# Score matmuls grouped by row group, value matmuls by half, and a second pair of probability buffers

### Which function is being tuned?

```python
q = rms_norm((x @ Wq).reshape(b, t, H, HD).transpose(0, 2, 1, 3), q_g)
kv = x @ Wkv
k = rms_norm((kv @ Wk).reshape(b, t, H, ROPE).transpose(0, 2, 1, 3), k_g)
v_c = (kv @ Wv).reshape(b, t, H, HD - ROPE).transpose(0, 2, 1, 3)
scores = jnp.einsum('bhtr,bhsr->bhts', q[..., :ROPE], k) / math.sqrt(HD)
scores = jnp.where(causal, -jnp.inf, scores)
probs = jax.nn.softmax(scores, axis=-1)
out_c = jnp.einsum('bhts,bhsd->bhtd', probs, v_c)
```

### What was edited?

In a pass the score matmuls go by row group (all four heads of group 0, then of group 1, and so on) where they went round the four groups. The value matmuls take the eight heads of half 0 first and then those of half 1, where they went by head number. The probabilities alternate between two pairs of buffers from pass to pass; the second pair is the scratch tiles `scr` and `scr2`, so the steps that build the keys also wait for the reads of these.

```diff
+        def pb(par, hf, off=0, w=1024):
+            base = (o_probs + 1024 * hf) if par == 0 else \
+                   (o_scr if hf == 0 else o_scr2)
+            return tl(base + off, w)
...
-            probs_read = [d0, d0]
+            probs_read = {(p_, h_): d0 for p_ in range(2) for h_ in range(2)}
+            pcnt = [0]
...
+                    av_order = ([h for h in range(16) if h % 4 < 2] +
+                                [h for h in range(16) if h % 4 >= 2])
...
+                        par = pcnt[0] % 2
+                        pcnt[0] += 1
                         t_exp = [None, None]
                         lastb = [None] * 4
-                        for h in range(16):
-                            r, j = h % 4, h // 4
+                        for r in range(4):
+                          for j in range(4):
+                            h = 4 * j + r
                             lastb[r] = mm(
                                 setap2(r, 128 * j, 128),
...
-                            te = act(lambda e, hf=hf: e.activation(
-                                probs(hf), ps[:, 1024 * hf:1024 * hf + 1024],
+                            te = act(lambda e, hf=hf, par=par: e.activation(
+                                pb(par, hf), ps[:, 1024 * hf:1024 * hf + 1024],
                                 AF.Exp, bias=zcol(), scale=1.0),
                                 waits=[lastb[2 * hf], lastb[2 * hf + 1],
-                                       probs_read[hf], t_z])
+                                       probs_read[(par, hf)], t_z])
...
-                        for head in range(16):
+                        for head in av_order:
...
-                            pslice = probs(r // 2, 512 * (r % 2) + 128 * j, 128)
+                            pslice = pb(par, r // 2, 512 * (r % 2) + 128 * j, 128)
...
-                                probs_read[r // 2] = t_mm
+                                probs_read[(par, r // 2)] = t_mm
```

More of the change, by code:

```diff
@@ L804, in emit @@
                     t_k2 = dve(lambda e, j=j: e.tensor_tensor(
-                        scr(0, sup_w), khat(j), khat(j), OP.mult), waits=[t_e])
+                        scr(0, sup_w), khat(j), khat(j), OP.mult),
+                        waits=[t_e] + ([probs_read[(1, 0)]] if j == 0 else []))
                     for ch in range(nch):
@@ L815, in emit @@
                                                  bias=epsrm(32, 16), scale=1.0 / ROPE),
-                          waits=[tmm, t_eps])
+                          waits=[tmm, t_eps, probs_read[(1, 1)]])
                 t_r = act(lambda e: e.activation(probs(0, 0, sup_w)[32:48, :],
@@ L819, in emit @@
                                                  bias=zcol(32, 16), scale=-0.5),
-                          waits=[t_r, t_z, probs_read[0]])
+                          waits=[t_r, t_z, probs_read[(0, 0)]])
                 t_prev_lnk = t_r
@@ L828, in emit @@
                                  waits=[t_r, w.tok("dv")], inc=ch == nch - 1)
-                    probs_read[0] = tmm
+                    probs_read[(0, 0)] = tmm
                     t_rp = dve(lambda e: e.tensor_copy(scr(0, sup_w), ps[:, 0:sup_w]),
```

### What does the profiler show before the change?

How to read it: one execution, slowest core, us unless ns; L and a number is a source line. 1 busy time by engine, 2 the same in 40 slices (tenths; PEclk the granted TensorE clock), 3 DMA queues, 4 the chain that set the end, 5 groups by cost and what they waited for, 6 DMA issues and landing times.

```text
span 5141.3 us, 61902 instructions; the slowest of 8 cores (5118.9 to 5141.3 us)
## 1 busy us (share of the span) xinstructions
PE 3176.5 (62%) x26106; PEld 2349.4 (46%) x26106; DVE 1220.2 (24%) x2264; ACT 603.1 (12%) x587; POOL 85.2 (2%) x164
## 2 busy tenths in 40 slices
PE   0455577777411354667777776777776776763787
PEld 0233355555300121224666665465662665453777
DVE  7322211111377667621000000100002000113000
ACT  0000000000000000001323332133330332120000
POOL 0000000000000000000000000000000000001111
PEclk6555677777655667786877777687776887675889
DMA  3111200000000010100000000000000000000222
GB/s 121 54 37 37 65 10 13 13 13 13 13 17 17 12 33 17 33 25 1 1 1 1 1 1 1 1 1 1 1 1 0 1 2 1 17 22 5 62 64 65
DMA packets 50904, 101.99 MB, mean 20 GB/s; under 512 B 8582, under 2 KB 26822, under 8 KB 50632
## 3 DMA queue, kind: packets, MB, share of 16 engines
q1 hardware_dynamic: 45512, 89.50, 5.4%
q0 software_dynamic: 5120, 8.53, 0.6%
HBM read 81.09 MB, written 16.78 MB: 19 GB/s over the span
## 4 chain that ended last, share of the span: by engine, by line
PE 59%; DVE 19%; issue 11%; ACT 7%; DMA 3%; SPq 1%; DVEq 1%; POOL 0%; ACTq 0%; POOLq 0%
PE psA L151 31%; PE psB L151 22%; ACT arena L902 6%; PE psA L156 5%; DMA arena<-xown 1%; DVE arena L498 1%; SPq L144 1%; DVE arena L391 1%; DVE arena L389 1%; DVE arena L730 1%; DVEq L108 1%; DVE arena L590 1%; DVE arena L394 1%; DMA arena<-arena 1%; DVE arena L851 1%
## 5 line engine op out<-in xcount | busy, mean ns | idle before, releaser
L151 PE MATMUL psA<-arena 32*128 32x128 f32 (+5 forms) x15616 | 1626.9, 330 | 337.0 <-DVE arena L974 102.4
L151 PE MATMUL psB<-arena 128*64 128x128 f32 (+3 forms) x9814 | 1296.4, 383 | 670.2 <-ACT arena L902 504.4
L151 PEld LDWEIGHTS psA<-arena 32*128 32x128 f32 (+4 forms) x15616 | 1327.3, 224 | 665.5 <-issue 632.1
L151 PEld LDWEIGHTS psB<-arena 128*64 128x64 f32 (+3 forms) x9814 | 918.0, 188 | 993.7 <-issue 978.8
L156 PE MATMUL psA<-arena 128*128 128x128 f32 (+1 forms) x608 | 262.3, 431 | 909.7 <-DVE arena L379 459.7
L902 ACT ACTIVATE arena<-psA,arena 128x1024 f32<-128x1024 f32 x544 | 580.0, 1111 | 1584.3 <-PE psA L151 1584.3
L156 PEld LDWEIGHTS psA<-arena 128*128 128x128 f32 (+1 forms) x608 | 105.6, 174 | 1067.3 <-issue 1067.3
L934 DVE TENSOR_TENSOR arena<-psB,arena 128x1024 f32<-128x1024 f32 x24 | 29.4, 1224 | 1046.5 <-PE psB L151 1046.5
L930 DVE COPY arena<-psB 128x1024 f32<-128x1024 f32 x16 | 19.6, 1224 | 775.3 <-PE psB L151 775.3
L620 ACT ACTIVATE arena<-psB,arena 16x128 f32<-16x128 f32 x16 | 5.8, 360 | 1187.7 <-PE psB L151 1187.7
L813 ACT ACTIVATE arena<-psA,arena 16x1024 f32<-16x1024 f32 x4 | 4.4, 1107 | 1062.2 <-PE psA L151 1062.2
(11 more groups left out here) (84 smaller groups left out, 914.2 us busy)
## 6 DMA issues: line engine op xcount, KB each, us to landing
arena<-xb SPq DMA_DIRECT2D x64, 512.0 KB, 3.4
arena<-xown SPq DMA_DIRECT2D x48, 512.0 KB, 4.2
out<-arena SPq DMA_DIRECT2D x32, 256.0 KB, 2.4
arena<-out POOLq DMA_DIRECT2D x128, 64.0 KB, 2.5
out<-arena SPq DMA_DIRECT2D x128, 64.0 KB, 2.0
arena<-wq SPq DMA_DIRECT2D x8, 512.0 KB, 9.1
arena<-fw SPq DMA_DIRECT2D x8, 512.0 KB, 3.3
arena<-wop SPq DMA_DIRECT2D x8, 512.0 KB, 4.7
```

Of the source, the lines that this page charges most:

```text
L151: lambda e: e.matmul(out, lhsT, rhs, start=start, stop=stop, tile_position=tp, skip_group_check=skipg),
```

### What were the times without the change?

| what | value |
|---|---|
| time before, median of 2 (lowest to highest) | 5170.23 us (5148.76 to 5191.7) |
| time of the profiled execution | 5142.97 us |
| span of its slowest core (core 7) | 5141.3 us |
| TensorE matmul busy | 3176.5 us, 62% |
| VectorE busy | 1220.2 us, 24% |
| ScalarE busy | 603.1 us, 12% |
| mean granted TensorE clock, by core | 0.719 to 0.735 |
| chain that ended last | TensorE 59%, VectorE 19%, issue 11%, ScalarE 7% |

### What did the forecast say?

In-order TensorE in the 272-pass attention loop was taken as the bound: 240 unmasked passes save 170 us, 32 masked lose 42, so 130 us off, with 45 taken back at half clock; predicted 5085 us, between 4960 and 5330.

### What happened to the run time?

Run time went down by 4.7%.

| | before | after |
|---|---|---|
| median, us (lowest to highest) | 5147.32 (5139.1 to 5246.03), 10 runs | 4910.58 (4901.99 to 5050.21), 11 runs |
| ratio after / before | 1 | 0.9527, 95% interval 0.9485 to 0.9569 |
| profiled execution, us | 5142.97 | 4910.08 |
| mean granted TensorE clock, by core | 0.719 to 0.735 | 0.761 to 0.779 |

The change makes the kernel 4.7% faster. In some executions the cores of one die run at a lower granted clock than those of the other (0.727 to 0.753 beside 0.761 to 0.779 in the one of 5050.21 us); the ratios leave these out.

What follows compares the result with a forecast made beforehand.

Steps and rivals of the forecast that it cites:

- most of both waits: Attention loop: first exponential starts after half the scores, second runs under the first half of the values, removing most waiting.
- fewer gaps would keep the clock up: TensorE in the attention loop: condition for gaining against the mean pass of 6.47 us; faster by over 2% had chance 0.42.
- the chance of 0.42: The prediction's chance that the whole kernel gets faster by over 2%; within 2% had 0.30.
- The pass at full clock: Attention pass after the change: scores end at 3.3, second exponential at 4.5, second half of values at about 5.75 us.
- The price of the scores: Score matmuls sharing a row group, priced like mask matmuls: 126 ns each, 4.0 us, less perhaps 0.7, giving 3.3 us.
- The pass before: Attention loop before: values, their waits and scores add up to 6.47 us a pass, over 272 passes.
- The clock that is not won back: Attention loop after: some passes still at half clock take back 45 us of the 130 us gained.
- The masked passes: 32 attention passes whose mask already hides the first exponential lose about 1.3 us each, 42 us.
- The way to the other side: Clock still falls in the values: pass 7.0 us, time about 5315 us; slower by over 2% had chance 0.28.
- The second pair of buffers: Double-buffered probabilities remove nothing by themselves, since the exponential already finds its buffer read.

### Why the prediction got the direction right and the size wrong

**The main cause of the outcome** is the new order of the value matmuls: it lets the second exponential run under the first half of the values, so the wait of 0.56 us in mid-values goes, and with it, in most passes, the fall of TensorE's granted clock to half speed. With this order alone the kernel took 4625.07 us, 0.8975 of the kernel before: the waits fell by 154 us, and the same value and score matmuls ran 363 us faster (values 569.8 instead of 872.5 us). That this speed comes from the clock and not from the order was shown from both sides, once by taking idle time away and once by putting it back. With the old orders and two useless matmuls in the second wait the granted clock over 40 us of the loop was 1.00, and the time 0.9284 of before. With the new value order and the idle time put back ahead of the first exponential, it took 5144.94 us, and the values 790.8 us. Filling a wait also adds work, which alone might hold the clock; the value order adds none, and holding back the exponential takes no work from TensorE.

**The score order takes over half of it back.** With four neighbours in one row group, 32 score instructions take 2.82 us instead of 1.17; alone, this order made the kernel slower, 5328.05 us (ratio 1.0338). On top of the value order it costs 0.9527 / 0.8975 = 1.06, about 6%. The prediction took the change as one piece, "most of both waits", and did not ask what each order is worth. The first wait that the score order hides (1.39 to 0.25 us) is smaller than what it adds (1.65 us): the full-clock pass is 5.19 us in the whole change and 4.59 us with the value order alone. It costs clock too: 54 of the 240 unmasked passes of the whole change lose it, and none with the value order alone.

**Predicted: faster, 5085 us, in 4960 to 5330. Measured: 4910.58 us, below the range.** The mechanism was right in that the gain comes from the clock and not from a shorter pass at full clock, and the hidden waits came as forecast: 504 us of them became 78. But that fewer gaps would keep the clock up was a condition with no row behind it, and the chance of 0.42 says as much. That it came out was in part luck, since the score order alone also left fewer gaps (0.92 us of idle time in a pass where there were 1.95) and lost the clock. The size was wrong: the predicted gain was 85 us (from the 5170.23 us known then), the measured one 237 (5147.32 - 4910.58).

- *The step that failed: the pass at full clock, put at 5.75 us, measured 5.19.* The price of the scores, 126 ns for each instruction, taken from the mask matmuls, less 0.7 us, gave 3.3 us; the trace has 2.82 us, 88 ns each. The error counts again in the rest, since the prediction let the second exponential wait for the late scores. In the trace the scores end before the first exponential does, the second follows at once, and the values run 2.20 us without a break. 0.56 us on 240 unmasked passes is 134 us.
- *The pass before, put at 6.47 us.* This is a mean of scores, waits and values over all 272 passes, and the masked ones have shorter waits and no slow values. The 240 unmasked passes alone, from the start of their scores to the start of the next, average 6.65 us. The saving was counted on these, so 0.18 us each, 43 us, was missed.
- *The clock that is not won back, put at 45 us without a row for it.* The unmasked passes of the kernel after average 5.51 us, 0.32 us over a full-clock pass: 77 us. This error, 32 us, went the other way.
- *The masked passes, put at a loss of 42 us,* went from a mean of 8.69 to 9.74 us, 34 us: nearly right, 8 us.

85 + 134 + 43 - 32 + 8 = 238 us, with 237 measured. The clock by itself is more than the whole gain: the unmasked passes of the kernel before lay 6.65 - 5.25 = 1.40 us above full clock, those after 0.32 us, which is 259 us on 240 passes; the masked passes took 34 us of it back, and the shorter full-clock pass (5.25 to 5.19 us) gave 14.

**The way to the other side was a real one, for half of the change.** The prediction's worst case was a clock that still falls in the values, passes of 7.0 us and 5315 us. That is what the score order alone does: unmasked passes of 7.13 us in the mean, value matmuls of a pass at a granted clock of 0.51, 5328.05 us. What kept the whole change from it was the value order.

**The second pair of buffers** was put at nothing, and is: with one pair the changed kernel has a ratio of 0.9532, with two 0.9527.

On the scores, the Trainium skill ("TensorE: Matmul & The Clock Gate", "Part 3: Packing small matmuls — row/col tiling") says that matmuls of 32 rows run concurrently when each lands in a row group of its own, and gives 3.07 times the speed for four of them on 512 columns. The trace agrees in kind: 2.82 / 1.17 = 2.4 times, for these float32 matmuls of 128 columns.

On the clock, the same page ("A second HAM failure mode: psum-queue depth-cycling") tells of a kernel whose short idle stretches between groups of matmuls made the clock swing between its two levels. The trace of before agrees: in a slow pass (about 3002 to 3008 us) the granted clock is 0.50 over the values that follow the two waits, 0.93 over the scores that come next, and 1.00 over the wait behind them.

What stays open is which property of a pass decides. By idle time in a full-clock unmasked pass, and by how many of the 240 unmasked passes of the slowest core (in the first row, of core 7) lost the clock (values over 2.35 us, with 2.2 at full clock):

| kernel | scores | idle, us | passes that lost the clock |
|---|---|---|---|
| exponential held back, value order new | round the groups | 1.98 | 216 |
| before | round the groups | 1.39 + 0.56 | 214 |
| second wait filled | round the groups | 1.39 | 7 |
| value order alone | round the groups | 1.39 | 0 |
| first wait filled | round the groups | 0.56 | 0 |
| score order alone | by group | 0.25 + 0.67 | 204 |
| the whole change | by group | 0.25 | 54 |

Within one order of the scores, less idle time kept the clock in more passes. Between the two orders idle time does not rank the kernels, and TensorE with the score order alone was busy for 88.5% of the time. What the order of the scores does to the clock, apart from the waits, was not tried. Nor do the waits of a single pass decide: the kernel before has passes of 5.25 us (near 4204 us) and of over 6.8 us (near 3000 us) with the same two waits, and the slow ones follow one another in long runs, up to the next masked pass or the next building of keys.

### What carries over to other kernels?

When an engine consumes the output of two instructions of another, let its order follow the order in which they arrive: taking all heads of the first exponential before those of the second cost nothing and was worth 10%. Price a short wait on TensorE also by the granted clock of the matmuls behind it, and test that by filling the wait with matmuls that nobody reads: two per pass made this kernel 7% faster without hiding anything. Before taking matmuls out of an interleaving of row groups to get a result sooner, compare the wait that this removes with what the lost concurrency adds (1.14 us against 1.65 us here), and time each reordering alone.

### What was not expected of the hardware?

- More work made the kernel faster: with 1088 extra instructions in the second wait, 195 us of TensorE time, it took 0.9284 of the time of the kernel before.
- A granted clock of 0.76 over 100 us in which TensorE is busy for 88.5% (score order alone), beside 1.00 over 40 us in which it is busy for 28.5 of 40 us, 71% (value order alone): the busy share does not tell which kernel keeps its clock.
- Score matmuls in one row group take 88 ns each where the full-array mask matmuls average 126 ns (128.7 us / 1024), and their weight loads run beside them: loads are busy for 2.62 us of the 2.82.
